# Half projections written to the work banks in every slot and placed ahead of the values

## The chip, the cores and the metric

The program runs on one core of one Trainium2 chip. The metric is the device time of one execution in microseconds (us). Three runs of the kernel before gave 2411.72, 2418.06 and 2421.06 us; the median is 2418.06 us.

## The reference

Eight images of 1024 tokens (32 x 32) with 128 channels, in fp32, go through four attention blocks. Blocks 0 and 1 have eight heads of 16 channels, blocks 2 and 3 have one head of 128 channels (the batch of the later blocks follows from the input, eight images again). Cut to what matters, a block is:

```
xn  = norm(x)                      # group norm (blocks 0, 1, 3) or layer norm (block 2)
q, k, v = xn @ w_qkv + biases      # three projections of [1024, 128]
p   = softmax(q k^T * scale)       # 1024 x 1024 for every head
x   = skip + (p v) @ w_out + b_out
```

Each projection is a matmul of 128 x 128 with 128 x 1024, and the kernel does it in two halves of 512 columns: k0, k1, q0, q1, v0, v1 for one image and block, and out0, out1 for the output projection of blocks 0 and 1. These are the *half projections* of the title.

## The kernel before

**The program is one hand-made list.** The class `Plan` builds `order`, a list of items; all five engines walk through that list and each does its own part of every item. What stands in front of what in it is therefore the order on each engine's queue. Time in the list is counted in *beats*. A "head" beat is a *slot* of the attention with eight heads; there are 512 (16 stages, one for a block and an image, with 4 rounds of 8 slots each). "Full" beats, for the blocks with one head, stand in rows between the stages.

**What a slot holds.** Four kinds of work, and each has a letter in the pattern strings of `beat` (line 307):

- **P**: a *pair*, two score matmuls of 64 rows (line 1233) into one half of the PSUM tensor `pairs`, that ScalarE reads with one exponential of 128 x 1024 (line 879). Two pairs in a slot. `pairs` has two halves, used in turn.
- **T**: *tiles*, score matmuls of 62 rows (line 1205) for a later round, each into one bank of the PSUM tensor `work`; VectorE takes the row maximum of each (line 1001). The planner spreads them: three or four in most slots. `work` has three banks, used in turn, so each item in `work` waits until the item three before it in `work` has been read.
- **V**: the *values* of the slot before: four matmuls of 128 rows x 32 columns (eight instructions in the trace, line 1257) into `outs`.
- **C**: whatever *chunk* of the other work falls into this slot (the list `extra`): a half projection, a whole transpose of an image (`in`, `up`, `back`), the two small matmuls of a group norm (`gn1`, `gn2`), and the DMA items that belong to them.

The 64-row matmuls of P and T use the upper or the lower half of TensorE's rows in turn, and two of them run at the same time. C and V use all 128 rows.

**A half projection** is one matmul (two instructions in the trace): k and q at line 1182, out at line 1187, and v as four short ones (eight in the trace) at line 1176. A k or q half is then read twice: ScalarE writes its upper part (line 849), and behind that VectorE writes the rest, the difference of the two (line 987, the item `rest`). A v half is read by ScalarE alone (lines 841 and 843), an out half by VectorE alone (line 980). Until all its readers are done the bank is not given back. `place_remainders` puts the item `rest` into the list: behind the tile that follows the chunk, or directly before the values or the DMA write that follow it.

**Which PSUM a half uses.** `narrow` is the set of halves that go to a bank of `work`: before, those in full beats. All others take a half of `pairs` (of which they fill one bank of two), and so take a turn in its ring. `in_pairs` and `in_work` decide by that set, and `count` works out for each item whom it waits for.

**An item `shift`** closes the row maxima of a round: a small transpose of `neg_max` (line 1193) into a bank of `work`, copied by ScalarE (line 858) and VectorE (line 993), and four DMAs. It stands behind one of the tiles of a slot, once in eight slots.

Of the kernel before, what the change touches and what calls it, by code (L numbers as in the profile page):

```python
# [68 lines left out]
class Plan:  # L69
# [5 lines left out]
    def __init__(self):  # L75
        self.beats, self.head_beat, self.full_beat = [], {}, {}
        n = 0
        for g in range(len(HEAD_STAGES)):
            for s in range(STAGE_SLOTS):
                self.head_beat[g, s] = len(self.beats)  # L80
                self.beats.append(("head", STAGE_SLOTS * g + s))
            for _ in range(KT * FULLS_AFTER.get(g, 0)):
                self.full_beat[n] = len(self.beats)
                self.beats.append(("full", n))
                n += 1
        self.full_tiles = n
        self.full_index = {s: k for k, s in enumerate(FULL_STAGES)}
        self.head_index = {s: g for g, s in enumerate(HEAD_STAGES)}
        self.extra, self.available = {}, {}
        self.place_chunks()  # L90
        self.tiles = self.place_tiles()
        self.shifted = set()
        self.narrow = {c for b, (kind, _) in enumerate(self.beats) if kind == "full"
                       for c in self.extra.get(b, []) if c[0] == "chunk" and c[1] in HALVES}
        self.order = self.first()
        for b in range(len(self.beats)):
            self.order += self.beat(b)
        m = self.full_tiles // 2 - 1
        self.order += self.full_values(2 * m + 1) + [("y", m)]
        self.place_remainders()  # L100
        self.count()
# [203 lines left out]


    PATTERNS = {0: "PCPV", 1: "TPCPV", 2: "TPCTPV", 3: "TPCTPTV", 4: "TPCTTPTV"}
    CHUNK_PATTERNS = {0: "PCPV", 1: "TPCPV", 2: "TPCTPV", 3: "TPCTPTV", 4: "TPCTTPTV"}

    def beat(self, b):  # L310
        kind, n = self.beats[b]
# [8 lines left out]
        if kind == "head":  # L320
# [14 lines left out]
            chunk = any(c[0] == "chunk" and c[1] not in NO_BANK for c in extra)  # L335
            for step in (self.CHUNK_PATTERNS if chunk else self.PATTERNS)[min(4, len(groups))]:
                if step == "P" and pairs:
# [1055 lines left out]
```

How the kernel before makes its waits and increments, by code:

```python
                def load(i):  # L671
                    if i >= 2:
                        sp.wait_ge(*tmp_free(("load", i)))
                    sp.dma_start(loaded_image(i), image_at(x, i)).then_inc(image_loaded[i % 2], 16)
# [1 line left out]
                def write(g, c):  # L676
                    n, half, at = SPLIT[c][0], half_of(SPLIT[c]), (4 * g + c) % PARTS_RING
                    sp.wait_ge(*taken(SPLIT[c], *HEAD_STAGES[g]))
                    if g > 0:
                        sp.wait_ge(stacked[n + "0"], 32 * g)
                        sp.wait_ge(stacked[n + "1"], 32 * g)
                    for b, part in enumerate(K_PART if n == "k" else Q_PART):
                        to = k_scratch[b, :, :, half, :] if n == "k" else q_scratch[b, :, half, :, :]
                        to = to.rearrange("r h t -> h r t")
                        sp.dma_start(to, parts[:, at, part, :].bitcast(F32)).then_inc(parts_out[at], 16)
# [1 line left out]
                def read(g, piece):  # L688
                    n, at = piece[0], half_of(piece)
                    first = 0 if n == "k" else 2
                    if g == 0:
                        sp.wait_ge(ones_ready if n == "k" else zeros_ready, 2)
                    if g >= 2:
                        sp.wait_ge(pair_full, 2 * STAGE_SLOTS * (g - 1))
                    for c in range(4 * g + first, 4 * g + first + 2):
# [13 lines left out]
                def shift(r):  # L710
                    first, a, i = heads_of(r)
                    sp.wait_ge(*taken("shift", r))
                    for half in range(2):
```

## Time and profile before

| what | value |
| --- | --- |
| median of three runs | 2418.06 us (2411.72 to 2421.06) |
| the profiled execution | 2416.01 us |
| its span, first to last instruction | 2414.0 us |
| mean granted TensorE clock | 0.977 |
| TensorE matmuls (PE) | 2256.7 us busy, 93% of the span |
| VectorE (DVE) | 1794.8 us, 74% |
| ScalarE (ACT) | 1489.1 us, 62% |
| GpSimd (POOL) | 117.9 us, 5% |

Around the span lie 2.0 us of the execution. Matmul ends are modelled, so PE's busy time is read by the starts: the time of a slot is the distance from the first matmul of one V to the first of the next. Engines keep separate queues in order; an engine that stands in front of a wait holds back all that is queued behind it.

### The profile page before, as it was taken

To read this page: it belongs to the slowest core of one execution; us is meant where nothing else is said; L and a number is where in the kernel's file an instruction comes from. 1 tells how busy PE (TensorE), PEld (TensorE's weight loads), DVE (VectorE), ACT (ScalarE), POOL (GpSimd) and SP (SyncE) were. 2 spreads that over 40 slices of the span, in tenths; PEclk is the share of its full clock that TensorE was granted. 3 is DMA by queue.
4 is the path that set the end of the run, shared out by engine and by line. 5 is a ranking of instruction groups with operands and counts; after the bars stand their busy time and mean duration, and the time that the engine had idled before them with its cause. 6 is when DMAs were issued, how large, how long until landed. Compare 5 with 4: busy or idle time off the path is not lost.

```text
span 2414.0 us, 34392 instructions
## 1 busy us (share of the span) xinstructions
PE 2256.7 (93%) x13298; PEld 1167.2 (48%) x13298; DVE 1794.8 (74%) x3350; ACT 1489.1 (62%) x1721; POOL 117.9 (5%) x118
## 2 busy tenths in 40 slices
PE   3999899999999899999999999999999999998999
PEld 2333333333543357433573336633376334744888
DVE  4898789888878877787767877788777875773443
ACT  1366566667567664677547774477745876467555
POOL 2000000000000000000000000000000000000000
PEclk7799999999999999999999999999999999999999
DMA  4211240303030304012030211303012030000000
GB/s 146 74 33 45 70 106 27 89 28 80 14 101 2 106 1 110 14 40 68 17 94 15 81 26 40 84 1 106 1 57 58 1 88 19 6 6 1 5 5 19
DMA packets 55218, 113.78 MB, mean 47 GB/s; under 512 B 6288, under 2 KB 9104, under 8 KB 54928
## 3 DMA queue, kind: packets, MB, share of 16 engines
q1 hardware_dynamic: 55056, 111.58, 17.4%
q8 instruction: 107, 1.75, 0.3%
q14 instruction: 55, 0.45, 0.1%
HBM read 55.98 MB, written 54.53 MB: 46 GB/s over the span
## 4 chain that ended last, share of the span: by engine, by line
PE 72%; DVE 19%; ACT 5%; issue 3%; DMA 0%; SPq 0%; POOL 0%; ACTq 0%; DVEq 0%; POOLq 0%
PE work L1205 17%; PE outs L1257 16%; DVE part_max L1001 13%; PE outs L1295 9%; PE pairs L1273 8%; PE pairs L1233 7%; PE pairs L1131 5%; PE pairs L1182 4%; ACT probs L879 2%; PE pairs L1176 2%; PE work L1182 1%; DVE stats L924 1%; PE pairs L1187 1%; DVE o_turn L1013 1%; ACT h L818 1%
## 5 line engine op out<-in xcount | busy, mean ns | idle before, releaser
L1001 DVE TENSOR_REDUCE part_max<-work 128x1 f32<-128x512 f32 x2048 | 1299.0, 681 | 324.0 <-PE work L1205 321.3
L879 ACT ACTIVATE probs<-pairs 128x1024 f32<-128x1024 f32 x1024 | 1016.9, 1022 | 431.2 <-PE pairs L1233 417.4
L1205 PE MATMUL work<-k_stack,q_stack 62*128 62x512 f32 x2048 | 785.0, 473 | 46.9 <-DVE part_max L1001 36.4
L1205 PEld LDWEIGHTS work<-k_stack,q_stack 62*128 62x128 f32 x2048 | 325.3, 189 | 681.5 <-DVE part_max L1001 552.1
L1233 PE MATMUL pairs<-q_stack,k_stack 64*128 64x512 f32 x2048 | 598.5, 443 | 10.7 <-ACT probs L879 8.0
L1257 PE MATMUL outs<-probs,v_heads 128*32 128x512 f32 x4096 | 555.6, 615 | 0.0
L886 ACT ACTIVATE probs<-pairs,neg_max 128x1024 f32<-128x1024 f32 x128 | 142.7, 1115 | 284.6 <-DVE neg_max L1033 284.6
L1233 PEld LDWEIGHTS pairs<-q_stack,k_stack 64*128 64x128 f32 x2048 | 262.1, 187 | 72.7 <-ACT probs L879 49.2
L1295 PE MATMUL outs<-v_full,probs 128*128 128x128 f32 x2048 | 252.8, 276 | 7.5 <-issue 7.5
L1295 PEld LDWEIGHTS outs<-v_full,probs 128*128 128x128 f32 x2048 | 246.5, 192 | 25.5 <-issue 17.1
L1033 DVE TENSOR_REDUCE neg_max<-pairs 128x1 f32<-128x1024 f32 x128 | 156.6, 1223 | 126.1 <-PE pairs L1273 125.9
L1273 PE MATMUL pairs<-k_full,q_full 128*128 128x512 f32 x768 | 211.8, 411 | 8.1 <-ACT probs L886 5.5
L1273 PEld LDWEIGHTS pairs<-k_full,q_full 128*128 128x128 f32 x768 | 134.3, 188 | 65.6 <-issue 26.3
L1257 PEld LDWEIGHTS outs<-probs,v_heads 128*32 128x32 f32 x4096 | 81.2, 109 | 162.3 <-issue 156.5
L895 ACT COPY probs<-pairs 128x1024 f32<-128x1024 f32 x128 | 129.7, 1013 | 48.4 <-PE pairs L1131 47.3
L1131 PE MATMUL pairs<-avg,probs 128*128 128x128 f32 x1024 | 135.6, 276 | 3.8 <-ACT probs L886 3.7
L1131 PEld LDWEIGHTS pairs<-avg,probs 128*128 128x128 f32 x1024 | 114.4, 141 | 33.2 <-issue 25.1
L1182 PE MATMUL pairs<-h,w 128*128 128x512 f32 x192 | 111.6, 666 | 13.7 <-ACT probs L879 10.4
L778 POOL TENSOR_TENSOR o_both<-o_turn,o_inv 128x256 f32<-128x256 f32 x64 | 39.7, 620 | 1446.4 <-DVE o_inv L1016 1446.4
L1176 PE MATMUL pairs<-w,h 128*128 128x128 f32 x384 | 56.5, 291 | 5.2 <-DVE parts L987 5.0
L1176 PEld LDWEIGHTS pairs<-w,h 128*128 128x128 f32 x384 | 47.3, 194 | 21.6 <-issue 14.3
L1013 DVE STREAM_TRANSPOSE o_turn<-outs 128x512 f32<-128x512 f32 x64 | 45.2, 707 | 16.4 <-PE outs L1257 16.1
(110 smaller groups left out, 959.5 us busy)
## 6 DMA issues: line engine op xcount, KB each, us to landing
k_scratch<-parts SPq DMA_DIRECT2D x96, 256.0 KB
q_scratch<-parts SPq DMA_DIRECT2D x96, 256.0 KB
k_stack<-k_scratch SPq DMA_DIRECT2D x64, 384.0 KB, 9.6
q_stack<-q_scratch SPq DMA_DIRECT2D x64, 384.0 KB, 10.9
q_stack<-shift_parts SPq DMA_DIRECT2D x256, 4.0 KB
tmp<-x SPq DMA_DIRECT2D x7, 512.0 KB, 4.0
out<-y SPq DMA_DIRECT2D x14, 256.0 KB, 2.1
w<-weights SPq DMA_DIRECT2D x1, 1152.0 KB, 7.0
```

The lines of the kernel that those rows point to most:

```text
L879: nc.scalar.activation(probs[:, plan.prob[u], 2 * n:2 * n + 2, :], pairs[:, plan.half["pair", t], :, :], ACT.Exp, scale=HEAD_SCALE).then_i ...
L886: nc.scalar.activation(p_full[:, n % 2, :], bank_of(("scores", n)), ACT.Exp, bias=neg_max1[:, n % SUMS:n % SUMS + 1], accum_out=sum1[:, n ...
L1001: nc.vector.tensor_reduce(part_max[:, r % 2, column:column + 1], bank_of(("tile", r, n)), AX_X, ALU.max, negate=True).then_inc(tile_max, 1)
L1033: nc.vector.tensor_reduce(neg_max1[:, n % SUMS:n % SUMS + 1], bank_of(("scores", n)), AX_X, ALU.max, negate=True).then_inc(f_max, 1)
L1131: last = nc.tensor.transpose(bank[:, P * n:P * (n + 1)], source(j), ident)
L1176: last = nc.tensor.matmul(bank[:, P * j:P * (j + 1)], h_of(layer, i)[:, P * t:P * (t + 1)], w_of(layer, 2), start=True, stop=True)
L1182: last = nc.tensor.matmul(bank, w_of(layer, "qk".index(kind)), h_of(layer, i)[:, columns_of(half)], start=True, stop=True)
L1205: nc.tensor.matmul(bank_of(("tile", r, n)), qs[rows, i, a, heads, P * t:P * (t + 1)], ks[rows, i, keys, heads, :], start=True, stop=True). ...
L1233: last = nc.tensor.matmul(pairs[:, plan.half["pair", t], half, :], ks[rows, i, key // QT, first + n, P * (key % QT):P * (key % QT + 1)], q ...
L1257: last = nc.tensor.matmul(outs[2 * HD * n:2 * HD * (n + 1), :], v_heads[:, i, key, at:at + 2 * HD], probs[:, plan.prob[u], n, :], start=ke ...
L1273: last = nc.tensor.matmul(pairs[:, plan.half["scores", n], half, :], q_full[:, k % 2, q, queries], k_full[:, k % 2, key, columns_of(half)] ...
L1295: last = nc.tensor.matmul(outs[:, P * j:P * (j + 1)], pT_full[m % 2][:, k, P * j:P * (j + 1)], v_full[:, at % 2, k, :], start=k == 0, stop ...
```

## The change

Two edits. All half projections, in slots as in full beats, become `narrow`, so that they write a bank of `work` and not a half of `pairs`. And in a slot that holds a chunk which uses PSUM, the chunk no longer stands between the first pair and the tiles, but behind all pairs and tiles of the pattern and directly before the values. The transposes `in`, `up` and `back` stay in `pairs` (they fill both its banks) and `gn1` and `gn2` in `work`, but they move with the pattern too. Slots without such a chunk keep the old pattern.

```diff
-        self.narrow = {c for b, (kind, _) in enumerate(self.beats) if kind == "full"
+        self.narrow = {c for b in range(len(self.beats))
                        for c in self.extra.get(b, []) if c[0] == "chunk" and c[1] in HALVES}
...
-    CHUNK_PATTERNS = {0: "PCPV", 1: "TPCPV", 2: "TPCTPV", 3: "TPCTPTV", 4: "TPCTTPTV"}
+    CHUNK_PATTERNS = {0: "PPCV", 1: "TPPCV", 2: "TPTPCV", 3: "TPTPTCV", 4: "TPTTPTCV"}
```

TensorE, a slot with three tiles and the half k1 of block 2; the first row is the V before it, the last its own V. Before:

```order
L1257 MATMUL outs<-probs,v_heads 32x512 x4
L1205 MATMUL work<-k_stack,q_stack 128x512
L1233 MATMUL pairs<-q_stack,k_stack 128x512 x2
L1182 MATMUL pairs<-h,w 128x512
L1205 MATMUL work<-k_stack,q_stack 128x512
L1233 MATMUL pairs<-q_stack,k_stack 128x512 x2
L1205 MATMUL work<-k_stack,q_stack 128x512
L1257 MATMUL outs<-probs,v_heads 32x512 x4
```

Now, the same slot on TensorE:

```order
L1257 MATMUL outs<-probs,v_heads 32x512 x4
L1205 MATMUL work<-k_stack,q_stack 128x512
L1233 MATMUL pairs<-q_stack,k_stack 128x512 x2
L1205 MATMUL work<-k_stack,q_stack 128x512
L1233 MATMUL pairs<-q_stack,k_stack 128x512 x2
L1205 MATMUL work<-k_stack,q_stack 128x512
L1182 MATMUL work<-h,w 128x512
L1257 MATMUL outs<-probs,v_heads 32x512 x4
```

The projection moved from between the 64-row matmuls to their end, and from `pairs` to `work`. With four tiles the slot reads T P T, T P T, C, V in the same way.

VectorE, the same run of halves (k0 is the first row of L987). Before:

```order
L1053 SCALAR_TENSOR_TENSOR y<-outs,inv,y 128x128 x2
L1001 TENSOR_REDUCE part_max<-work 128x1 x2
L987 SCALAR_TENSOR_TENSOR k_full<-pairs,vec,k_full 128x512
L1001 TENSOR_REDUCE part_max<-work 128x1 x3
L987 SCALAR_TENSOR_TENSOR k_full<-pairs,vec,k_full 128x512
```

Now, on VectorE:

```order
L1053 SCALAR_TENSOR_TENSOR y<-outs,inv,y 128x128 x2
L1001 TENSOR_REDUCE part_max<-work 128x1 x3
L987 SCALAR_TENSOR_TENSOR k_full<-work,vec,k_full 128x512
L1001 TENSOR_REDUCE part_max<-work 128x1 x3
L987 SCALAR_TENSOR_TENSOR k_full<-work,vec,k_full 128x512
```

The rest of a half now stands behind the maximum of its slot's last tile instead of that of its second tile. On ScalarE the upper part stands behind both exponentials of its slot instead of behind the first.

## Rows read from the trace of the kernel before

**Rows 1.** The page: busy time by engine (share of the span), instructions.
```profile
PE 2256.7 (93%) x13298; PEld 1167.2 (48%) x13298; DVE 1794.8 (74%) x3350; ACT 1489.1 (62%) x1721; POOL 117.9 (5%) x118
```

**Rows 2.** The page: shares of the chain that ended last, by engine.
```profile
PE 72%; DVE 19%; ACT 5%; issue 3%; DMA 0%; SPq 0%; POOL 0%; ACTq 0%; DVEq 0%; POOLq 0%
```

**Rows 3.** PE groups of the halves in pairs: count, busy, mean ns, idle before.
```profile
L1182 PE MATMUL pairs<-h,w 128*128 128x512 f32 x192 | 111.6, 666 | 13.7 <-ACT probs L879 10.4 <-ACT h L818 2.8 <-DVE parts L987 0.5
L1176 PE MATMUL pairs<-w,h 128*128 128x128 f32 x384 | 56.5, 291 | 5.2 <-DVE parts L987 5.0 <-ACT probs L879 0.2
L1187 PE MATMUL pairs<-oT,w 128*128 128x512 f32 x50 | 27.5, 631 | 8.4 <-DVE oT L1028 6.0 <-ACT probs L879 1.2
```

**Rows 4.** Timeline, PE, plain three-tile slot: start us, length, instruction, idle before.
```profile
1148.35 1.07 PE L1257 MATMUL outs<-probs,v_heads 128*32 128x512 f32 x8
...
1150.14 0.40 PE L1205 MATMUL work<-k_stack,q_stack 62*128 62x512 f32 x1
1150.47 1.06 PE L1257 MATMUL outs<-probs,v_heads 128*32 128x512 f32 x8
```

**Rows 5.** Timeline of the same slot on DVE and ACT.
```profile
1149.87 1.89 DVE L1001 TENSOR_REDUCE part_max<-work 128x1 f32<-128x512 f32 x3 [0.52 <-PE work L1205]
...
1150.16 1.94 ACT L879 ACTIVATE probs<-pairs 128x1024 f32<-128x1024 f32 x2 [0.84 <-PE pairs L1233]
```

**Rows 6.** Timeline, PE, a three-tile slot with the half k1.
```profile
983.21 1.07 PE L1257 MATMUL outs<-probs,v_heads 128*32 128x512 f32 x8
...
984.88 1.12 PE L1182 MATMUL pairs<-h,w 128*128 128x512 f32 x2
985.93 0.50 PE L1205 MATMUL work<-k_stack,q_stack 62*128 62x512 f32 x1
...
986.78 1.06 PE L1257 MATMUL outs<-probs,v_heads 128*32 128x512 f32 x8
```

**Rows 7.** Timeline of the same half on ACT (upper part) and DVE (rest).
```profile
986.04 0.69 ACT L849 ACTIVATE k_full<-pairs,vec 128x512 fp32r<-128x512 f32 x1
...
987.08 0.74 DVE L987 SCALAR_TENSOR_TENSOR k_full<-pairs,vec,k_full 128x512 fp32r<-128x512 f32 x1
```

**Rows 8.** Timeline, PE and then DVE, a plain four-tile slot.
```profile
1001.03 1.07 PE L1257 MATMUL outs<-probs,v_heads 128*32 128x512 f32 x8
...
1003.31 0.50 PE L1205 MATMUL work<-k_stack,q_stack 62*128 62x512 f32 x1
1003.73 1.07 PE L1257 MATMUL outs<-probs,v_heads 128*32 128x512 f32 x8
...
1002.56 2.48 DVE L1001 TENSOR_REDUCE part_max<-work 128x1 f32<-128x512 f32 x4 [0.53 <-PE work L1205]
```

**Rows 9.** Timeline, PE, the two V around a four-tile slot with a half.
```profile
699.25 1.07 PE L1257 MATMUL outs<-probs,v_heads 128*32 128x512 f32 x8
...
702.89 1.06 PE L1257 MATMUL outs<-probs,v_heads 128*32 128x512 f32 x8
```

**Rows 10.** Timeline, PE, a four-tile slot with a half and a shift.
```profile
414.47 1.06 PE L1257 MATMUL outs<-probs,v_heads 128*32 128x512 f32 x8
...
419.82 0.28 PE L1193 MATMUL work<-avg,neg_max 128*16 128x128 f32 x1 [1.26 <-DVE part_max L1001]
420.03 1.07 PE L1257 MATMUL outs<-probs,v_heads 128*32 128x512 f32 x8
```

**Rows 11.** Timeline, PE, a slot whose k0 follows the norm's apply.
```profile
1122.91 1.06 PE L1257 MATMUL outs<-probs,v_heads 128*32 128x512 f32 x8
...
1126.26 1.60 PE L1182 MATMUL pairs<-h,w 128*128 128x512 f32 x2 [1.61 <-ACT probs L879]
...
1129.36 1.45 PE L1257 MATMUL outs<-probs,v_heads 128*32 128x512 f32 x8
```

**Rows 12.** Timeline, PE, the transposes of `in` and the V behind them.
```profile
1019.17 1.09 PE L1131 MATMUL pairs<-avg,tmp 128*128 128x128 f32 x8
...
1021.09 1.07 PE L1257 MATMUL outs<-probs,v_heads 128*32 128x512 f32 x8
```

## The prediction

> **What bounds the kernel now.** I read the page first: TensorE is busy 93% of the span, VectorE 74%, ScalarE 62% [rows 1], and the chain that ended last lies on TensorE for 72% and on VectorE for 19% [rows 2]. So the order on TensorE and its waits for VectorE set the time, and a slot is the piece to reason in. Then I read the timeline of single slots, each from the start of one V to that of the next. A plain slot with three tiles takes 1150.47 - 1148.35 = 2.12 us [rows 4], and the same with the half k1 in it 986.78 - 983.21 = 3.57 [rows 6]: the half costs 1.45. It holds TensorE itself for only 984.88 to 985.93, 1.05 us. The missing 0.40 is what it costs to cut the row of 64-row matmuls in two; TensorE shows no wait there. A plain slot with four tiles takes 2.70, and with a half 3.64 [rows 8, 9]. The plain one is set by a loop: the fourth tile waits until the first one's maximum has freed its bank.
>
> **What is moved.** Halves in `pairs`: 192/2 + 384/8 + 50/2 = 96 + 48 + 25 = 169 [rows 3]; the six of the opening stay, so 163 move. By the program's order 72 of them stand alone in a slot with three tiles and no shift (36 k or q, 26 v, 10 out), 33 in one with four, 13 in a slot with a shift, 6 are k0 straight behind an `apply`, and 39 lie elsewhere (two chunks in a slot, other tile counts, beside full beats). No instruction is added or removed; the sum is one of order and waits.
>
> **Three tiles.** I set the V before at 0. The three maxima start at 1149.87 - 1148.35 = 1.52 and take 1.89 together; four take 2.48 [rows 8], so each further one costs 0.59 and the first 0.70 (they overlap by 0.1); the two exponentials start at 1.81 and end at 3.75 [rows 5]. The last tile starts at 1.79 and V would follow at 2.12 [rows 4]; now the half does. It writes the bank of the first tile, whose maximum ends at 1.52 + 0.70 = 2.22; with 0.05 to the release (the fourth tile of [rows 8] starts at 2.28, its bank's maximum ended at 1.53 + 0.70) the half starts at 2.27, and V 1.05 later, at 3.32. That is 0.25 less than 3.57. Nothing more follows for v and out: ScalarE copies v behind the exponentials, VectorE reads out behind its maxima, both before the third work item behind needs the bank.
>
> For k and q more hangs on it. The upper part stands behind the second exponential now: 3.73 to 4.42 by its 0.69, then the rest to about 5.18 by its 0.74 [rows 7]. VectorE, in order, stands idle in front of it from 1.52 + 1.89 = 3.41 on. Counted from the next V (3.32) the rest ends at 1.86: the next slot's first maximum starts 0.1 before that, at 1.76 and not at 1.52, and ends at 2.46; the third tile, which wants this half's bank, starts at 1.91 instead of 1.79. So the next half starts at 2.51 and its V at 3.56. That slot's rest ends at 5.18 again, 1.62 from its V, which delays nothing, and the run swings between 3.32 and 3.56. Mean 3.44: 36 x (3.44 - 3.57) = -4.7. For v and out 3.32 with one slot in six behind a rest at 3.56 I take 3.36: 36 x (-0.21) = -7.6.
>
> **Four tiles: dearer.** The half now takes the second tile's bank, whose maximum ends at 1.53 + 0.70 + 0.59 = 2.82 [rows 8]. So it starts at 2.88 and V at 3.93, against 3.64 [rows 9]: +0.29. TensorE waits there, though VectorE keeps up. Nineteen of the 33 stand at the 3.6 shown and pay it, +5.5; the other 14 are longer today by waits of their own, and I leave them at zero.
>
> **Shift slots.** In [rows 10] the slot takes 420.03 - 414.47 = 5.56: the shift waits 1.26 for a maximum that stands behind the rest, which stands behind the upper part. Now the rest is last. Shift at 2.88 and half at 3.5, V at 4.55: 1.0 less. Some of the 13 stall on other things; I take 0.8 each, -10.4 (bounds: 0 and 1.3).
>
> **k0 behind an apply.** The slot of [rows 11] takes 6.45; TensorE idles 1.61 in front of k0 because `pairs` is still held by an exponential that the apply has pushed back on ScalarE. Behind all tiles, in `work`, k0 would start about when the second pair's exponential frees its half anyway. I take 0.8 off each of the six, -4.8 (bounds 0 and 2).
>
> **Whole transposes.** `in`, `up` and `back` stay in `pairs`, and behind two pairs their half is that of the first pair: they start after its exponential, which is the first of the two that start at 1.81 and take 1.94 [rows 5], so near 2.85, and V at about 3.9 against the 3.57 of today, in which the transposes take 1.09 [rows 12]. Twelve slots stand so: +0.33 each, +4.0.
>
> **What I set at zero.** `gn1` and `gn2` (38 slots): they wait for VectorE before and after; later in their slot they spare it one round trip and lose the head start of the next step. The 39 other halves: between a gain as in three tiles (39 x -0.25 = -10) and a loss as in four (+11). The parts' DMAs: each k or q half of the first two blocks issues its writes on SyncE behind the rest; that ends later in its own slot by less than one us and the stacked copy is read a stage later, and the shift's DMAs of the same slot now stand ahead of the write. GpSimd's root behind `gn2` is wanted a slot later; it is busy 5% [rows 1].
>
> **Sum.** -4.7 - 7.6 + 5.5 - 10.4 - 4.8 + 4.0 = -18.0 on the profiled execution's 2416.01 (span 2414.0 and 2.0 around it): 2398. The median of the runs, 2418.06, is 2 us higher; I do not add that.
>
> **A term that no row shows** is the step from a half straight to V, both with all 128 rows but 128 columns against 32. I took it as free, since the tile behind the half starts 1.05 after it [rows 6]. The nearest row the other way is the shift's transpose, 0.21 before V [rows 10], where eight transposes take 1.09, 0.14 each [rows 12]: 0.07 more, and for 163 halves 11 us. I stay with free, because the tile after a half also changes the array's shape and pays nothing visible. The Trainium skill, TensorEngine Tiling (Array Packing), section Key Properties, says "Changing tiling mode (not just tile) drains the TensorE". By that rule the cut in [rows 6] is one drain saved and the step to V is another that stays; the 0.40 there agrees with the first half, and no row here shows the second. The rival below is its result.
>
> **Rivals.**
>
> 1. *The step to V costs.* Each of the 163 halves pays the 0.07: 2398 + 11 = 2409. For it speaks [rows 10], against it [rows 6].
> 2. *VectorE in front of the rest (slower).* The whole gain for k and q hangs on the rest ending no later than 1.79 - 0.05 = 1.74 after the next V, about where I have it (1.62 and 1.86). If the upper part comes later than I think, because the next pair's exponential or a DMA wait on the parts ring gets in front, each 0.1 is lost on TensorE in the third tile and again in the half behind it. With the rest 0.65 late, in the 36 slots and in about 22 with four tiles or a shift, that is 58 x 0.65 = 38: 2436. For it: VectorE would stand idle 1 us in every such slot; against it: ScalarE has 1 us of slack in a slot of 3.4 us (two exponentials and 0.69).
> 3. *More waits go than I counted.* Shift slots give 1.3, k0 slots 1.6 and each `gn` slot 0.2: 13 x 0.5 + 6 x 0.8 + 38 x 0.2 = 19 more: 2379. For it: they all wait for VectorE in the middle of a slot; against it: VectorE's own work stays.
>
> **How the numbers follow.** Forecast 0.48, rival 1 0.22, rival 2 0.18, rival 3 0.12. The forecast's own range is 2385 to 2411 (the zero terms and the bounds of shift and k0). A measurement of this kernel can tell about 0.5% from no change: 12 us, so faster means under 2406 and slower over 2430. Faster: 0.38 of the forecast, 0.08 of rival 1, all of rival 3: 0.58. Same: 0.10 + 0.14 + 0.03 = 0.27. Slower: 0.15. The range runs from 2376 to 2428.
>
> **What would show it.** In the changed profile: slots with three tiles and v or out at 3.3 between V starts, k and q in turn 3.3 and 3.6; four-tile slots at 3.9, with TensorE's wait for the second tile's maximum in front of the half; VectorE idle about 1 us in front of each rest, put down to ScalarE's upper part; the slots with a shift under 4.7. Rival 1 shows as more than 1.1 us from a half to its V, rival 2 as third tiles that wait for the rest. I am wrong if the slots with three tiles stay at 3.57, or the four-tile ones pass 4.1.

## The result: 2429.43 us, slower by 0.4%

The changed kernel took 2429.43 us (median of 7 runs, 2423.62 to 2431.68) beside 2419.44 for the kernel before (7 runs, 2411.72 to 2421.06): a ratio of 1.0039, interval 1.0025 to 1.0054. The forecast was 2398 and its range ended at 2428, so both the direction and, by 1.4, the range were wrong. The profiled execution took 2427.89, with a span of 2425.9, 11.9 more than before; all comparisons of slots below are between these two executions.

The page of the changed kernel, in the columns of [rows 1 to 3]: busy time by engine, shares of the chain that ended last, and the group of the k and q halves.

```profile
PE 2260.7 (93%) x13298; PEld 1170.2 (48%) x13298; DVE 1792.0 (74%) x3350; ACT 1469.2 (61%) x1721; POOL 117.9 (5%) x118
...
PE 64%; DVE 25%; ACT 7%; issue 4%; DMA 1%; SPq 0%; POOL 0%; ACTq 0%; DVEq 0%; POOLq 0%
...
L1182 PE MATMUL work<-h,w 128*128 128x512 f32 x248 | 142.9, 665 | 11.5 <-DVE part_max L1001 6.7
```

TensorE and VectorE work nearly as long as before (4.0 more and 2.8 less). What moved is the chain: 8 points of its share went from TensorE to the other engines, 6 of them to VectorE, and the wait in front of the halves that is now the largest is one for VectorE's maxima (6.7 of 11.5). The totals do not say where; for that I cut the trace at each start of a V, gave each stretch its kind by the program's order, and set the sums of the two traces side by side (us):

| kind of stretch (number) | predicted | after - before |
|---|---|---|
| three tiles, k or q half (36) | -4.7 | +1.4 |
| three tiles, v or out half (36) | -7.6 | -6.9 |
| four tiles and a half (33) | +5.5 | +10.7 |
| half and shift (13) | -10.4 | -9.2 |
| k0 behind an `apply` (6) | -4.8 | -2.2 |
| whole transposes (12) | +4.0 | +4.3 |
| `gn` slots (38) | 0 | -1.4 |
| other slots with halves or transposes | 0 | -0.4 |
| slots with tiles alone | 0 | -1.8 |
| stretches that hold rows of full beats (13) | 0 | **+16.9** |

These sum to +11.4 of the 11.9. Without the last line the change gains 5.5; the last line, which the prediction set at zero, is more than the whole loss.

**What came as worked out.** TensorE of the changed kernel, two three-tile slots with q halves, in the columns of [rows 4]:

```profile
1084.50 1.06 PE L1257 MATMUL outs<-probs,v_heads 128*32 128x512 f32 x8
...
1086.78 1.13 PE L1182 MATMUL work<-h,w 128*128 128x512 f32 x2
1087.83 1.06 PE L1257 MATMUL outs<-probs,v_heads 128*32 128x512 f32 x8
...
1090.28 1.13 PE L1182 MATMUL work<-h,w 128*128 128x512 f32 x2
1091.33 0.64 PE L1257 MATMUL outs<-probs,v_heads 128*32 128x512 f32 x4
```

The half starts 2.28 behind V and the next V 1.05 later: 3.33, against 3.57 in [rows 6]. The slot behind it takes 1091.33 - 1087.83 = 3.50. VectorE shows why, in the same stretch:

```profile
1085.33 0.75 DVE L987 SCALAR_TENSOR_TENSOR parts<-work,vec,parts 128x512 fp32r<-128x512 f32 x1 [0.75 <-ACT parts L849]
1086.03 1.89 DVE L1001 TENSOR_REDUCE part_max<-work 128x1 f32<-128x512 f32 x3
1088.87 0.75 DVE L987 SCALAR_TENSOR_TENSOR parts<-work,vec,parts 128x512 fp32r<-128x512 f32 x1 [0.96 <-ACT parts L849]
1089.54 1.88 DVE L1001 TENSOR_REDUCE part_max<-work 128x1 f32<-128x512 f32 x3
```

The first maximum starts 1.53 behind one V and 1.71 behind the next, since the rest of the half stands in front of it: the swing that the prediction worked out as 3.32 and 3.56. The idle time of VectorE in front of each rest is there as well.

Four tiles and a half, TensorE of the changed kernel; then a slot with a half and a shift, and one with the transposes of `back`:

```profile
469.84 1.07 PE L1257 MATMUL outs<-probs,v_heads 128*32 128x512 f32 x8
...
472.72 1.12 PE L1182 MATMUL work<-h,w 128*128 128x512 f32 x2
473.77 0.64 PE L1257 MATMUL outs<-probs,v_heads 128*32 128x512 f32 x4
```

```profile
424.18 1.06 PE L1257 MATMUL outs<-probs,v_heads 128*32 128x512 f32 x8
...
427.05 0.28 PE L1193 MATMUL work<-avg,neg_max 128*16 128x128 f32 x1
427.65 1.12 PE L1182 MATMUL work<-h,w 128*128 128x512 f32 x2 [0.32 <-DVE part_max L1001]
428.70 0.64 PE L1257 MATMUL outs<-probs,v_heads 128*32 128x512 f32 x4
```

```profile
1120.77 1.06 PE L1257 MATMUL outs<-probs,v_heads 128*32 128x512 f32 x8
...
1123.68 1.10 PE L1131 MATMUL pairs<-avg,y 128*128 128x128 f32 x8 [0.48 <-ACT probs L879]
1124.71 0.64 PE L1257 MATMUL outs<-probs,v_heads 128*32 128x512 f32 x4
```

3.93, 4.52 and 3.94; worked out were 3.93, 4.55 and 3.9, from [rows 8], [rows 10] and [rows 12].

**What did not: the end of a row of full beats.** Five times k0 of an image stands in the slot directly behind such a row. TensorE before, from that slot's shift to V:

```profile
1559.43 0.28 PE L1193 MATMUL work<-avg,neg_max 128*16 128x128 f32 x1
1559.64 1.69 PE L1205 MATMUL work<-k_stack,q_stack 62*128 62x512 f32 x3
1561.26 1.13 PE L1182 MATMUL pairs<-h,w 128*128 128x512 f32 x2
1562.31 0.50 PE L1205 MATMUL work<-k_stack,q_stack 62*128 62x512 f32 x2
1562.74 1.07 PE L1257 MATMUL outs<-probs,v_heads 128*32 128x512 f32 x8
```

TensorE after, the same place (13.2 us later in its trace):

```profile
1572.59 0.28 PE L1193 MATMUL work<-avg,neg_max 128*16 128x128 f32 x1
1572.80 2.89 PE L1205 MATMUL work<-k_stack,q_stack 62*128 62x512 f32 x5
1576.29 2.07 PE L1182 MATMUL work<-h,w 128*128 128x512 f32 x2 [0.61 <-DVE part_max L1001]
1578.30 1.75 PE L1257 MATMUL outs<-probs,v_heads 128*32 128x512 f32 x8
```

From the tile behind the shift to V it was 3.10 and is 5.50. VectorE after, in front of it:

```profile
1572.69 0.69 DVE L1001 TENSOR_REDUCE part_max<-work 128x1 f32<-128x512 f32 x1 [1.76 <-PE work L1205]
...
1573.86 1.26 DVE L1001 TENSOR_REDUCE part_max<-work 128x1 f32<-128x512 f32 x2
1575.06 0.58 DVE L1053 SCALAR_TENSOR_TENSOR y<-outs,inv,y 128x128 f32<-128x128 f32 x2
1575.57 1.86 DVE L1001 TENSOR_REDUCE part_max<-work 128x1 f32<-128x512 f32 x3
```

The row's last PV instructions give VectorE nothing to do: it idles 1.76, as it does before. Then six tiles come at once, each of which takes it 0.63 to 0.69 and TensorE 0.40, and the row's two output instructions (`y`, 0.58) stand between the maxima. So VectorE falls behind within the slot. Before, k0 in `pairs` needed none of these, and it lay over just the time that VectorE took to catch up: the two tiles behind it found their banks free. After, the five tiles take 2.89 with waits in them, and k0 waits 0.61 more until 1576.29, when the maximum that started at 1575.57 is done. And then the clock is low. The stretch from k0, before and after: busy time and instructions of PE, PEld, DVE, ACT and POOL, then the granted clock, the DMA share and GB/s:

```profile
1561.20:1564.60 3.40, 3.40 (x17) 1.13 (x17) 3.40 (x8) 0.71 (x2) 0.00 (x0) 1.00 0.05 14
```

```profile
1576.30:1579.70 3.40, 3.40 (x10) 0.69 (x10) 1.71 (x3) 0.69 (x1) 0.00 (x0) 0.50 0.60 178
```

1.00 and 0.50: the upper and the lower of the two levels, 2.4 and 1.2 GHz. The higher DMA share of the second row is not what slows TensorE: before, the same transfers (`out` and the next load) took a share of 0.76 from 1564 to 1566 us, at a granted clock of 1.00. So k0 holds TensorE for 2.01 until V instead of 1.05, and V behind it 1.75 instead of 1.07. Of the 2.40, 1.44 are waits and 0.96 the clock. Measured from the row's last PV to V, the five ends take +2.40, +2.25, +2.40, +2.41 and +1.89, and the one with `up` +0.76: +12.1 together.

**And the start of such a row.** The other 4.8 are three rows that begin at the lower level (at 1187.2, 1477.3 and 1767.5 us), 1.6 each, though the order in the row is the same as before. TensorE before, then after, at the first of the transposes of a row (L1131) and the scores behind them (L1273):

```profile
1465.14 0.50 PE L1205 MATMUL work<-k_stack,q_stack 62*128 62x512 f32 x1 [1.25 <-DVE part_max L1001]
1465.57 1.09 PE L1131 MATMUL pairs<-avg,probs 128*128 128x128 f32 x8
1466.42 1.63 PE L1273 MATMUL pairs<-k_full,q_full 128*128 128x512 f32 x6
```

```profile
1476.66 0.50 PE L1205 MATMUL work<-k_stack,q_stack 62*128 62x512 f32 x1 [1.25 <-DVE part_max L1001]
1477.09 1.79 PE L1131 MATMUL pairs<-avg,probs 128*128 128x128 f32 x8
1478.53 2.65 PE L1273 MATMUL pairs<-k_full,q_full 128*128 128x512 f32 x6
```

The wait in front is 1.25 in both; only the clock differs.

### The profile page after: what moved, and what is told of

The parts are those of the page before. It is cut to its first block, busy times and chain, and to the rows that moved or that the text cites. A ratio compares the mean times of both kernels' runs of the same rounds, so it can differ in the third digit from the quotient of the medians.

```text
span 2425.9 us, 34392 instructions
## 1 busy us (share of the span) xinstructions
PE 2260.7 (93%) x13298; PEld 1170.2 (48%) x13298; DVE 1792.0 (74%) x3350; ACT 1469.2 (61%) x1721; POOL 117.9 (5%) x118
## 3 DMA queue, kind: packets, MB, share of 16 engines
q8 instruction: 107, 1.75, 0.3%
## 4 chain that ended last, share of the span: by engine, by line
PE 64%; DVE 25%; ACT 7%; issue 4%; DMA 1%; SPq 0%; POOL 0%; ACTq 0%; DVEq 0%; POOLq 0%
DVE part_max L1001 17%; PE outs L1257 15%; PE work L1205 12%; PE outs L1295 9%; PE pairs L1273 8%; PE pairs L1131 5%; PE work L1182 5%; PE pairs L1233 4%; ACT probs L879 4%; PE work L1176 3%; PE work L1187 1%; DVE o_turn L1013 1%; DVE stats L924 1%; ACT parts L849 1%; DVE parts L987 1%
## 5 line engine op out<-in xcount | busy, mean ns | idle before, releaser
L1001 DVE TENSOR_REDUCE part_max<-work 128x1 f32<-128x512 f32 x2048 | 1285.2, 681 | 298.5 <-PE work L1205 296.8
L879 ACT ACTIVATE probs<-pairs 128x1024 f32<-128x1024 f32 x1024 | 999.2, 1021 | 421.2 <-PE pairs L1233 409.6
L1233 PE MATMUL pairs<-q_stack,k_stack 64*128 64x512 f32 x2048 | 576.1, 438 | 13.1 <-ACT probs L879 11.4
L1233 PEld LDWEIGHTS pairs<-q_stack,k_stack 64*128 64x128 f32 x2048 | 271.6, 187 | 80.6 <-ACT probs L879 60.1
L1273 PE MATMUL pairs<-k_full,q_full 128*128 128x512 f32 x768 | 214.6, 415 | 8.1 <-ACT probs L886 5.5
L1257 PEld LDWEIGHTS outs<-probs,v_heads 128*32 128x32 f32 x4096 | 81.3, 109 | 189.2 <-issue 111.9
L1273 PEld LDWEIGHTS pairs<-k_full,q_full 128*128 128x128 f32 x768 | 136.6, 191 | 66.2 <-issue 26.3
L1182 PE MATMUL work<-h,w 128*128 128x512 f32 x248 | 142.9, 665 | 11.5 <-DVE part_max L1001 6.7
L1131 PE MATMUL pairs<-avg,probs 128*128 128x128 f32 x1024 | 137.7, 278 | 3.8 <-ACT probs L886 3.7
L1131 PEld LDWEIGHTS pairs<-avg,probs 128*128 128x128 f32 x1024 | 116.0, 143 | 33.2 <-issue 25.0
L1176 PE MATMUL work<-w,h 128*128 128x128 f32 x496 | 69.3, 285 | 6.2 <-DVE part_max L1001 2.7
L1176 PEld LDWEIGHTS work<-w,h 128*128 128x128 f32 x496 | 59.4, 191 | 23.1 <-DVE part_max L1001 21.4
L1182 PEld LDWEIGHTS work<-h,w 128*128 128x128 f32 x248 | 39.0, 193 | 52.6 <-DVE part_max L1001 36.0
```

What stands on the lines that cost most here:

```text
L879: nc.scalar.activation(probs[:, plan.prob[u], 2 * n:2 * n + 2, :], pairs[:, plan.half["pair", t], :, :], ACT.Exp, scale=HEAD_SCALE).then_i ...
L1001: nc.vector.tensor_reduce(part_max[:, r % 2, column:column + 1], bank_of(("tile", r, n)), AX_X, ALU.max, negate=True).then_inc(tile_max, 1)
L1131: last = nc.tensor.transpose(bank[:, P * n:P * (n + 1)], source(j), ident)
L1176: last = nc.tensor.matmul(bank[:, P * j:P * (j + 1)], h_of(layer, i)[:, P * t:P * (t + 1)], w_of(layer, 2), start=True, stop=True)
L1182: last = nc.tensor.matmul(bank, w_of(layer, "qk".index(kind)), h_of(layer, i)[:, columns_of(half)], start=True, stop=True)
L1233: last = nc.tensor.matmul(pairs[:, plan.half["pair", t], half, :], ks[rows, i, key // QT, first + n, P * (key % QT):P * (key % QT + 1)], q ...
```

## The experiments

The theory after the first comparison (A): the loss is the k0 directly behind a row of full beats, and the slots with four tiles take most of the gain that the others give. Rivals: the work bank itself costs, wherever the half stands; and, of the falls of the clock, that they are a matter of when a row begins and not of the order (F), or that they hang on the order ahead (G). What other letters stand for, each expectation says.

**The changed kernel again, `e0_again`**, no edit.

> The changed kernel once more, to see which of its losses come back in another execution. Theory A (the loss is made by the order at the two ends of a row of full beats): the half k0 behind each of the five rows waits again for VectorE for about 1.0 us, the clock is at its low level there again, and the time is 2424 to 2432 us. Rival B (the low stretches of the clock fall by chance and are the loss): the low stretches at the starts and ends of the rows of full beats lie elsewhere this time, and with fewer of them the time falls towards 2419.

2427.53 us, ratio 1.0058 (1.0041 to 1.0075). The clock is low at the same row starts and ends (1185.9, 1476.1, 1766.2 and 991.4, 1284.9, 1575.0, 1865.2, 2138.2 us): these falls came back at the same places in a second execution. The ends cost +1.45 to +2.40 this time.

**Old order behind full rows, `e1_edge_old`.** The slots behind a row (five with k0, one with `up`) keep their order and their `pairs` half; `e2_three_only` and `e3_wide_old` below differ in one line.

```diff
-        self.narrow = {c for b in range(len(self.beats))
+        self.narrow = {c for b, (kind, _) in enumerate(self.beats) if kind == "full" or self.moved(b)
...
+    def moved(self, b):
+        names = [c[1] for c in self.extra.get(b, []) if c[0] == "chunk"]
+        edge = b > 1 and "full" in (self.beats[b - 1][0], self.beats[b - 2][0])
+        tiles = len(self.tiles.get(b, []))
+        wide = any(n in ("in", "up", "back") for n in names)
+        return not edge          # e2: tiles <= 3      e3: not wide
...
-            for step in (self.CHUNK_PATTERNS if chunk else self.PATTERNS)[min(4, len(groups))]:
+            for step in (self.CHUNK_PATTERNS if chunk and self.moved(b) else self.PATTERNS)[min(4, len(groups))]:
```

> As the changed kernel, but the two slots directly behind a row of full beats keep the old order and the old bank: five halves k0 and one transpose go back to pairs, between the tiles. Theory A: each k0 starts right behind the third tile again, the five rows lose their 1.9 to 2.4 us at the end and the slot of k1 behind them falls from 4.0 to 5.1 back to about 3.4; together -14 us against the changed kernel, so about 2415, a ratio to before of 0.998. Rival B (the clock falls by chance): no more than -5 us, 2424. Rival C (the loss is in the four-tile slots): no change, 2429.

2413.58 us, 0.9994 (0.9984 to 1.0004). TensorE at the row end is again what it was:

```profile
1566.75 1.70 PE L1212 MATMUL work<-k_stack,q_stack 62*128 62x512 f32 x3
1568.38 1.12 PE L1189 MATMUL pairs<-h,w 128*128 128x512 f32 x2
1569.43 0.49 PE L1212 MATMUL work<-k_stack,q_stack 62*128 62x512 f32 x2
1569.86 1.07 PE L1264 MATMUL outs<-probs,v_heads 128*32 128x512 f32 x8
```

3.11 from tile to V. The six ends together differ by 0.0 from before, two rows still start at the lower level (+3.2). So putting six slots back takes the whole loss away. What is left is no gain either: three tiles -7.5, shift -10.8, k0 -2.4 stand against four tiles +10.8, transposes +5.4 and the row starts.

**New style in slots with up to three tiles, `e2_three_only`.**

> As the changed kernel, but slots with four tiles and more keep the old order, their halves in pairs. Theory A: the four-tile slots fall from 3.93 to 3.62 again (33 of them, -11 us) and the whole transposes and two-chunk slots there give 3 back, but the four-tile slots with a shift go up by 1.0 (four, +4); the rows of full beats lose as in the changed kernel. Together about -10, 2419, a ratio of 1.000. Rival C (the four-tile slots are the whole loss and the edge is none): -20, 2409.

2423.44 us, 1.0032 (1.0019 to 1.0044): a miss. The four-tile slots with halves are back at their old times (differences of at most 0.2), so +10.7 is theirs; but only 3.3 of the 9.2 in the shift slots is left, and stretches with full rows cost 13.8, all at their ends; no row start is low in this one.

**Old order with whole transposes, `e3_wide_old`.**

> As the changed kernel, but a slot with a whole transpose (in, up, back) keeps the old order. Theory A: the twelve slots that went from 3.57 to 3.93 go back, -4 to -5 us, 2425, a ratio to before of 1.002. Rival B: no change that can be told, 2429.

2417.53 us, 1.0010 (1.0001 to 1.0018), more than expected. The transposes are back at 3.56 to 3.58 a slot; the rest is the `up` end and two of the three row starts (+11.5 in place of +16.9 in the stretches with full rows). That a slot far ahead seemed to move the clock at a row start spoke for G; `e8` to `e11` below show that it also moves with the order unchanged.

**The bank alone, `e5_bank_only`**, and **the place alone, `e6_place_only`.** Between them they split the change: all halves in `work` with the old order, and all in `pairs` with the new one.

```diff
     # e5: in_bank returns True,  at_end returns False
     # e6: in_bank returns False, at_end returns True
-        self.narrow = {c for b in range(len(self.beats))
+        self.narrow = {c for b, (kind, _) in enumerate(self.beats) if kind == "full" or self.in_bank(b)
...
-            for step in (self.CHUNK_PATTERNS if chunk else self.PATTERNS)[min(4, len(groups))]:
+            for step in (self.CHUNK_PATTERNS if chunk and self.at_end(b) else self.PATTERNS)[min(4, len(groups))]:
```

> One edit alone: all halves in the work banks, but the chunk stays between the first pair and the tiles. Theory A: the cut in the 64-row matmuls stays, so three-tile slots stay at 3.57; with four tiles the last tile wants the half's bank, which the rest gives back only at about 4.3 after V, so k and q slots go from 3.62 to about 4.6 and v slots to 3.85; together +20, 2435, ratio 1.008. Rival D (the bank is where the gain comes from, the place only costs): three-tile slots fall under 3.5 and the time under 2415.

> The other edit alone: the chunk behind all pairs and tiles, the halves still in pairs. Theory A: the half wants the first pair's half of pairs and starts behind its exponential, at 2.9 after V, so V stands at 3.95 in slots with three and with four tiles alike: +0.38 in 72 slots, the shift slots -8, the ends of the full rows as in the changed kernel; together +35, 2450, ratio 1.014. Rival D: the place alone gives the 3.3 of the three-tile slots, time under 2430.

2454.82 us, 1.0153 (1.0135 to 1.0171), and 2460.06, 1.0171 (1.0158 to 1.0185): each part alone is three to four times as bad as both, and both are slower than expected (2435 and 2450). TensorE of the first, a four-tile slot:

```profile
470.93 1.06 PE L1275 MATMUL outs<-probs,v_heads 128*32 128x512 f32 x8
...
472.58 1.13 PE L1200 MATMUL work<-h,w 128*128 128x512 f32 x2
...
475.58 0.50 PE L1223 MATMUL work<-k_stack,q_stack 62*128 62x512 f32 x1 [1.20 <-DVE k_full L1005]
476.01 1.07 PE L1275 MATMUL outs<-probs,v_heads 128*32 128x512 f32 x8
```

The fourth tile wants the half's bank and waits 1.20 for the rest, which waits for ScalarE's upper part: 5.08 a slot where 3.61 stood. TensorE of the second, a three-tile slot:

```profile
1088.58 1.13 PE L1200 MATMUL pairs<-h,w 128*128 128x512 f32 x2 [0.52 <-ACT probs L897]
1089.64 1.06 PE L1275 MATMUL outs<-probs,v_heads 128*32 128x512 f32 x8
```

At the end of the slot the half in `pairs` waits 0.52 for an exponential: 3.96. So with four tiles the bank pays only where all tiles stand ahead of the half, so that its next user comes a slot later; with three tiles it can pay alone, 30 of the 72 slots take 3.36 to 3.42 in `e5_bank_only`. The place pays only in a bank that VectorE frees.

**Behind full rows the bank without the place, `e7_edge_work`.** As the changed kernel, but `at_end` returns `not edge`.

> As the changed kernel, but in the two slots behind a row of full beats the chunk keeps its old place while its bank stays in work: this parts bank from place at the edge. Theory A (the place does it: behind three tiles that VectorE reads only after the outputs of the full tiles): k0 starts right behind its tile without a wait for VectorE, the rows' ends are as before, time 2414 like the run with both undone, ratio 1.000. Rival E (the bank does it): k0 still waits about 1 us for a maximum, time 2427.

2416.94 us, 0.9992 (0.9980 to 1.0004). The five ends with k0 cost +0.8 to +1.1 in place of +1.9 to +2.4; the time is that of Theory A, but the ends are not free. One of them falls to the lower level just before V (at 1856.1 us), the one of +1.1. The place alone can be read from `e6_place_only`: +0.8 at three ends, where the five tiles take 2.90 and k0 follows at once, and +1.6 at the two where the clock falls. So bank and place cost about 0.8 each in waits, and both together bring the lower level at all five ends, where either alone brought it before V at one or two.

**Constant transposes at the opening, `e8_delay6` and `e9_delay12`.** Six or twelve of them ahead of the changed kernel's first work on TensorE.

```diff
+                for _ in range(6):          # e9: 12
+                    nc.tensor.transpose(outs[:, 0:P], ident, ident)
```

> The changed kernel with six more transposes of a constant on TensorE at the very start, which nothing reads: they delay all the rest by 1 to 2 us and change no order after it. The question is what decides the three low stretches of the clock at the starts of the rows of full beats (1187, 1477 and 1767 us), where the order is that of the kernel before, and which were there in both executions of the changed kernel. Theory F (they hang on when the stretch comes, not on its order): with the delay one or more of the three go or others come, and the time moves by other than the delay, between -6 and +4 us about 2429. Rival G (they hang on the order in the slots ahead): the same three come back, later by the delay, and the time is 2430 to 2432.

> The same with twelve such transposes, a delay of 2 to 4 us. Theory F: again another set of low stretches at the starts of the rows, at the ends of the rows (where k0 waits for VectorE) they stay or go as well, the time between 2422 and 2434. Rival G: the three starts and the ends are low as in the changed kernel, 2432.

2428.46 us, 1.0043 (1.0027 to 1.0059), and 2429.56, 1.0048 (1.0032 to 1.0065). But they did not make the rest later. TensorE's next wait is for VectorE, and it ends no later; `e0_again`, then `e9_delay12` (16.92 in the first execution of the changed kernel, without transposes):

```profile
15.67 0.59 PE L1158 MATMUL work<-mv,avg 128*128 128x1 f32 x2 [8.78 <-DVE mv L927]
```

```profile
15.62 0.58 PE L1158 MATMUL work<-mv,avg 128*128 128x1 f32 x2 [6.22 <-DVE mv L927]
```

So these two are further executions of the changed order, and not later starts. All five row ends fall in both. Three row starts fall in each, as in the first two executions, but in `e8_delay6` one of them is another row (low at 898.4, 1478.7 and 1768.8). The ends hang on the order; on the starts this did not decide.

**The same with the order before, `e10_before_delay6` and `e11_before_delay12`.** The edit of above in the kernel before.

> The kernel before with six constant transposes ahead of its first work on TensorE, so that everything behind starts later by up to a few us and the order is that of before throughout. It asks whether the low clock at the start of three rows of full beats (1.6 us each in the changed kernel) needs the changed order at all. Theory G (it hangs on the order of the slots ahead): no row start falls to the lower level, rows take 97.66 us up to the last PV as before, time 2415 to 2420 us. Theory F (any shift of a row can bring it): one to three of the five rows take 99.2 us, time 2418 to 2425.

> The same with twelve transposes. Theory G: no row start falls, 2415 to 2421 us. Theory F: other rows than with six take 99.2 us, or the falls behind an apply move (1126.8, 1416.9 and 1707.0 us in the kernel before).

2417.56 us, 1.0005 (0.9991 to 1.0018), and 2416.98, 1.0009 (0.9993 to 1.0024). In both, the same one of the five rows now starts at the lower level and takes 1.5 us longer up to its last PV; F had asked for other rows in the second. Here too TensorE's wait for VectorE swallows the transposes (it ends at 15.5 and 15.6 us, 16.0 in the kernel before). TensorE of the first, at the row of the rows above:

```profile
1462.60 0.50 PE L1205 MATMUL work<-k_stack,q_stack 62*128 62x512 f32 x1 [1.25 <-DVE part_max L1001]
1463.04 1.39 PE L1131 MATMUL pairs<-avg,probs 128*128 128x128 f32 x8
1464.07 2.91 PE L1273 MATMUL pairs<-k_full,q_full 128*128 128x512 f32 x6
```

So a row start can fall with every slot in its old order, and G as I put it is wrong. F is not shown: no later start was made, and nothing here tells the transposes from a mere repetition, in which the kernel before spreads from 2407 to 2422 us. Three starts fall in each of four profiled executions of the changed kernel; none, one and one in three of the order before. So the changed order seems to bring more of them, and why, and how much of the 4.8 comes back on average, stays open.

**A version from the slots that gained, `e4_chosen`.** New style in slots with fewer than four tiles, in those with a half and a shift, and with k0 behind an `apply`; old order and bank behind full rows, with whole transposes, in a round's second slot and in `gn2` with a shift: 156 of the halves in `work`.

```diff
+    def in_bank(self, b):          # at_end is the same
+        names, tiles, edge, wide, shift, apply, late = self.facts(b)
+        return not edge and not wide and not late and (apply or tiles < 4 or shift and any(n in HALVES for n in names)) and not (shift and "gn2" in names)
```

> The two edits only in the slots in which the traces showed a gain: slots with under four tiles, halves with a shift, k0 behind an apply; the old order and bank in the slots behind a row of full beats, with a whole transpose, in the second slot of a round (VectorE still has the outputs to turn there), with four tiles, and with gn2 and a shift. Theory A (losses and gains belong to their slots and add up): v -5.6, shift -9, k0 -2.4, out -1.8, gn -1.9, k and q and odd tile counts -3, no loss: 2392, a ratio to before of 0.990. Rival B (the clock's low stretches move to other places and take part of it back, as seen in the runs so far): 2400 to 2407, 0.995.

2401.81 us beside 2418.63, 0.9925 (0.9912 to 0.9939): faster than both kernels. Theory A's 2392 was missed; the time lies where Rival B has it, with part of the gain lost to the clock. Its row ends cost nothing, three of its row starts fall (+4.6), nearly all four-tile slots stand at their old times. That gains and losses add up slot by slot is therefore not shown.

## Why the prediction was wrong

- **The step that failed is "What I set at zero".** "The 39 other halves: between a gain as in three tiles (39 x -0.25 = -10) and a loss as in four (+11)." Five of these are the k0 behind full rows, and they, with `up` at a sixth end, cost 12.1 alone, 1.9 to 2.4 for each k0 where the bound was 0.28. I priced them by slots in which VectorE has caught up. At the end of a row it has not, and a half in `pairs` is work that TensorE does meanwhile. No row of such an end was read before the prediction. `e1_edge_old` shows the size: with those slots as before, the time is that of before. The rest of the forecast was too good as well: without the stretches of full rows the change gains 5.5 and not 18.0, and 6.1 of the difference are k and q with three tiles, 5.2 the four tiles and 2.6 k0 behind an `apply`.
- **The clock was no term.** The lower level costs 0.96 of the 2.40 at a row end and 1.6 at each of three row starts. [rows 11] held the hint: its V takes 1.45 and not 1.06.
- **Four tiles: right in kind, short in size.** 3.64 went to 3.93 as worked out, but the 19 slots that I let pay 5.5 paid 7.9: three of them, k0 in a slot in which VectorE also turns a round's outputs, grew by 0.85 each. The 14 that I left at zero paid 2.7: nine grew by 0.16 to 0.75, so there the new wait came on top of their own, four v halves near 3.98 did not change, and one k0 fell by 0.24.
- **Three tiles, k and q.** Of 36 slots 15 take 3.33 to 3.36 and 11 take 3.48 to 3.51, -4.2 in sum. The other ten take 3.86 to 5.06 and give back 5.6: some have VectorE's turn of the outputs in front of the maxima, others stand second behind a full row and inherit its delay. v and out (-6.9 for -7.6) held.
- **Shift and k0.** -9.2 for -10.4 held in sum. k0 behind an `apply` gave half of what I took (-2.2 for -4.8), and most of that is the clock: four of the six slots ran in part at the lower level before, 6.3 us in all, and two do now, 3.1 us. At the upper level the third of them takes 5.31 with the order before (in `e10_before_delay6` and `e11_before_delay12`) and 5.07 with the new one, a gain of 0.24 where I took 0.8.
- **The 0.40 for the cut.** I put the missing 0.40 of [rows 6] down to cutting the row of 64-row matmuls in two. The same slot shows a wait: the pair behind the half starts at 986.12, 0.19 behind the tile at 985.93, when the exponential that began at 985.04 has given back its half of `pairs`:

```profile
986.12 0.56 PE L1233 MATMUL pairs<-q_stack,k_stack 64*128 64x512 f32 x2
```

In `e5_bank_only`, which keeps the cut and changes the bank, tile and pair start together, and 30 such slots take 3.36 to 3.42: about 0.2 is left for the cut (3.38 - 2.12 - 1.05 = 0.21). The Trainium skill, TensorEngine Tiling (Array Packing), section Key Properties, has such a change drain the engine; the runs leave room for a drain of that size at the cut, and show none from the half to V (1.05 apart, the half's own time).

- **The rivals.** Rival 1 is refuted by that 1.05. Rival 2 had the right engine and the wrong place: VectorE does stand idle 0.75 to 0.96 in front of a rest, and third tiles are hardly later for it; the loss is where VectorE is full and not where it waits. Rival 3 did not come.

## What to carry to other kernels

A slot's price holds for slots in which the other engines stand as they do in the slot it was read from; before it is multiplied, look at one slot at each seam (behind a row of another kind, at a round's start, behind a long instruction) and ask which engine is behind there. Work that needs nothing from the late engine is worth most in front of its wait: here moving it behind cost 0.8 by itself, and the clock on top. A bank and a place go together: here each alone lost 1.5% and more, both 0.4%, and both in chosen slots won 0.75%.

## What the runs showed of the hardware

That a fall of TensorE's clock can be bound to a place in the program: at the five row ends it came in each of the six profiled executions with both edits there (the changed kernel, `e0_again`, `e2_three_only`, `e3_wide_old`, `e8_delay6`, `e9_delay12`), each time when k0 followed a run of tiles with short waits (0.61 in the rows above), and in none of the five with both old there. At row starts the same 1.25 wait was followed by the upper level in one execution and by the lower in another, with the slots in the same order. The low stretches of the profiled executions sum to 111.9 us before and 128.2 after. The Trainium skill, TensorE: Matmul & The Clock Gate, Part 1, says that the chip's look at activity runs freely beside the program, so that one kernel meets it in another phase in each run; the row starts agree with that, since which of them are low changed between executions of one order, and the row ends, low in every one, show that a place can be hit all the same. Executions of one kernel do spread with the clock: with six transposes ahead the changed kernel took 2413.78 at a mean granted clock of 0.978 and 2431.29 at 0.971.
